# Values of batch 0 between its keys and its queries, and the engines around them

### Which function is being tuned?

```python
x = _layernorm(builder_state, g1, beta1)
base_n = _layernorm(base_state, g1, beta1)
x = residual + _mha(x, base_n, W_qkv, b_qkv, W_o, b_o)      # softmax attention, queries from x, keys and values from base_n
residual = x
xn = _layernorm(x, g2, beta2)
U = (xn @ W_in.T + b_in) @ Bmat
def step(s, u_t):
    s = jax.nn.silu(s @ A.T) + u_t
    return (s, s)
_, states = jax.lax.scan(step, zeros, U.transpose(1, 0, 2))  # 256 steps in sequence
x = residual + einsum('tbs,sh->bth', states, Cmat)
return x + (program_probs.mean(axis=1) @ W_prog.T + b_prog)[:, None, :]
```

### What was edited?

The projection of the values of batch 0 moves between its keys and its queries, and the transposition of batch 1's context between the values and the queries; the transposition of batch 1's states moves ahead of the first scores. The loads of the weights, the list of banks and ScalarE's list follow that order. VectorE normalises the states of batch 1, which GpSimd did, and ScalarE copies the queries of batch 0 out of PSUM, which VectorE did. The products that raise the clock are 13 instead of 11, three more stand behind the first transposition, and they write another PSUM unit.

```diff
-        singles = [("context", 0), ("keys", 0), ("x", 0), ("queries", 0), ("context", 1), ("values", 0), ("keys", 1), ("x", 1),
+        singles = [("context", 0), ("keys", 0), ("x", 0), ("values", 0), ("context", 1), ("queries", 0), ("x", 1), ("keys", 1),
...
             sp.dma_start(wkv[:, :, 0:H], wkvT[:, :, 0:H]).then_inc(wk_in, 16)
+            sp.dma_start(wkv[:, :, H:2 * H], wkvT[:, :, H:2 * H]).then_inc(wv_in, 16)
+            load_c(1)
             sp.dma_start(wq[:], wqT).then_inc(wq_in, 16)
-            load_c(1)
-            sp.dma_start(wkv[:, :, H:2 * H], wkvT[:, :, H:2 * H]).then_inc(wv_in, 16)
             load_x(1)
...
                     deviations(b, 0, x_moments[b], x_rstd[b])
-                    normalise(x_in, b, 0, x_rstd[b], x_normed[b])
+                    if b > 1:
+                        normalise(x_in, b, 0, x_rstd[b], x_normed[b])
...
             states(0)
+            keep_values(0)
             context(1)
-            keep_values(0)
+            queries(0)
+            states(1)
             keys(1)
-            states(1)
             queries(1)
...
             state_statistics(1)
-            dve.wait_ge(q_psum, 1)
-            for g in range(NG):
-                last = dve.tensor_scalar(qT[0][:, g], bank_of("queries", 0)[:, g], bq[:, g:g + 1], None, ALU.add)
-            last.then_inc(q_done, 1)
+            normalise(x_in, 1, 0, x_rstd[1], x_normed[1])
             context_statistics(2)
...
-                    pe.matmul(bank[0][:, 0, 0:P], ident[:], ident[:], start=True, stop=True)
+                    pe.matmul(unit[2][:, 0, 0:P], ident[:], ident[:], start=True, stop=True)
...
-                transposes(x_in, b, halves, x_normed[b], b < 1).then_inc(xT_psum, 1)
+                transposes(x_in, b, halves, x_normed[b], b < 2).then_inc(xT_psum, 1)
...
-            raise_clock(11)
+            raise_clock(13)
             context_transposed(0)
+            raise_clock(3)
             keys(0)
             x_transposed(0)
+            project_values(0)
+            context_transposed(1)
             queries(0)
-            context_transposed(1)
-            project_values(0)
+            x_transposed(1)
             scores(0, 0)
             keys(1)
-            x_transposed(1)
             scores(0, 1)
```

### What did one profiled run look like?

One profiled execution on the slowest core, in us unless ns is written; L12 is line 12 of the kernel. 1 busy time (PEld: TensorE's weight loads), 2 busy tenths in 40 slices (PEclk: granted clock), 3 DMA queues, 4 the chain that ended last, 5 costly groups with the idle time before them and its releaser, 6 DMA issues.

```text
span 206.8 us, 8172 instructions; the slowest of 8 cores (202.1 to 206.8 us)
## 1 busy us (share of the span) xinstructions
PE 195.8 (95%) x3720; PEld 121.8 (59%) x3720; DVE 68.3 (33%) x188; ACT 79.6 (38%) x316; POOL 35.2 (17%) x45
## 2 busy tenths in 40 slices
PE   7589999999998899999999999999999999999991
PEld 7367777786786567566556556556646546433331
DVE  3654677234729422333223124113214113200000
ACT  2121447766571753333333333333333333333330
POOL 2216579930000110201102001101100200200000
PEclk9857999999999999999999999999999999999999
DMA  4999500000000000001000000001000000000000
GB/s 116 240 325 234 108 5 0 0 3 0 5 3 3 0 6 3 3 3 29 3 3 29 3 5 29 3 3 30 3 3 29 3 3 29 3 3 27 3 0 25
DMA packets 5714, 6.85 MB, mean 33 GB/s; under 512 B 496, under 2 KB 5168, under 8 KB 5680
## 3 DMA queue, kind: packets, MB, share of 16 engines
q1 hardware_dynamic: 5392, 6.19, 11.3%
q10 hardware_dynamic: 288, 0.14, 0.3%
HBM read 5.28 MB, written 1.05 MB: 31 GB/s over the span
## 4 chain that ended last, share of the span: by engine, by line
PE 90%; DMA 2%; DVE 2%; ACT 2%; issue 1%; SPq 0%; DVEq 0%; ACTq 0%
PE unit L889 33%; PE unit L1093 12%; PE bank L838 6%; PE bank L726 5%; PE bank L714 5%; PE unit L749 4%; PE unit L768 4%; PE bank L896 4%; PE unit L920 4%; PE bank L735 4%; DMA x_in<-in_x 2%; PE unit L931 2%; PE bank L882 2%; PE bank L693 2%; PE unit L772 1%
## 5 line engine op out<-in xcount | busy, mean ns | idle before, releaser
L889 PE MATMUL unit<-packed 128*32 128x192 f32 (+3 forms) x510 | 111.5, 313 | 0.0
L465 ACT ACTIVATE yu<-unit 64x4 f32<-64x4 f32 x255 | 43.6, 171 | 84.3 <-PE unit L1093 84.3
L1093 PEld LDWEIGHTS unit<-yu,packed 128*32 128x32 f32 x1020 | 36.8, 108 | 58.1 <-ACT yu L465 50.1
L1093 PE MATMUL unit<-yu,packed 128*32 128x4 f32 x1020 | 59.2, 183 | 0.1
L889 PEld LDWEIGHTS unit<-packed 128*32 128x32 f32 x510 | 42.6, 110 | 0.0
L838 PE MATMUL bank<-v_aug,probs_exp 128*32 128x33 f32 x896 | 31.6, 202 | 0.0
L341 POOL TENSOR_TENSOR rstd<-rstd,minus_half 128x1 f32<-128x1 f32 x8 | 4.4, 554 | 115.9 <-DVE rstd L624 115.9
L504 DVE TENSOR_REDUCE neg_max<-unit 128x4 f32<-128x1024 f32 x16 | 18.9, 1220 | 4.2 <-PE unit L749 3.7
L838 PEld LDWEIGHTS bank<-v_aug,probs_exp 128*32 128x32 f32 x896 | 19.8, 110 | 0.2 <-issue 0.2
L397 ACT ACTIVATE probs_exp<-unit 128x1024 f32<-128x1024 f32 x16 | 15.8, 1023 | 5.9 <-PE unit L772 5.9
L920 PE MATMUL unit<-packed,oT 128*32 128x128 f32 x224 | 12.3, 281 | 0.0
(11 more groups left out here) (119 smaller groups left out, 200.5 us busy)
## 6 DMA issues: line engine op xcount, KB each, us to landing
x_in<-in_x SPq DMA_DIRECT2D x4, 256.0 KB, 8.2
resid<-in_x SPq DMA_DIRECT2D x4, 256.0 KB, 10.5
out<-out_sb SPq DMA_DIRECT2D x8, 128.0 KB
c_in<-in_ctx SPq DMA_DIRECT2D x3, 256.0 KB, 8.6
packed<-in_pack SPq DMA_DIRECT2D x1, 736.0 KB, 10.8
wkv<-in_wkvT SPq DMA_DIRECT2D x2, 256.0 KB, 7.4
wq<-in_wqT SPq DMA_DIRECT2D x1, 256.0 KB, 6.9
prob_in<-in_ctxb_2048x SPq DMA_DIRECT2D x1, 256.0 KB, 8.1
```

Of the source, the lines that this page charges most:

```text
L465: act.activation(yu[0:S, t // TO, :, t % TO], z_bank, ACT.Silu).then_inc(y_ready, 1)
L889: pe.matmul(clock_bank[:, 0:columns], aT2[:, 0:HD], woT[:, 0, 0:columns], start=True, stop=True, tile_position=(0, P - HD))
L1093: z = pe.matmul(z_bank[HD * i:HD * i + HD], aT2[:, HD * i:HD * i + HD], yu[:, (t - 1) // TO, :, (t - 1) % TO], start=True, stop=True, tile ...
```

### How long did it take before?

| | |
|---|---|
| Time, median of 3 runs | 208.68 us (207.26 to 208.97) |
| Profiled execution, its own time | 208.57 us |
| Its span on the slowest core (core 7) | 206.8 us |
| Spans of all eight cores | 202.1 to 206.8 us |
| TensorE busy on core 7 | 195.8 us, 95% |
| VectorE, ScalarE, GpSimd busy | 68.3, 79.6, 35.2 us |
| Mean granted TensorE clock of cores 0 to 7 | 0.997, 0.989, 0.998, 0.995, 0.995, 1.000, 0.998, 0.974 |
| TensorE time by granted clock, core 7, 8.5 to 18 us | 0.50 in all three stretches looked at |

### What was predicted before the run?

TensorE on the slowest core was taken to bound the kernel. With 3.7 us off core 7, 203.2 us on the slowest core plus 1.8 above the span gave 205.0 us, between 203.7 and 207.6.

### Faster or slower?

New time over old: 0.989, so faster.

| | before | after |
|---|---|---|
| Median of 4 executions each | 208.0 us (207.26 to 208.97) | 205.7 us (205.62 to 205.99) |
| Ratio, 95% interval | | 0.989, 0.9845 to 0.9936 |
| Profiled execution, its own time | 208.57 us | 205.71 us |
| Spans of its eight cores | 202.1 to 206.8 us | 202.3 to 203.6 us |

The kernel became 2.3 us faster. The quick cores did not: the quickest ended at 202.1 us before and at 202.3 after. What went is the slow end of the spread. These are the spans and mean granted TensorE clocks of three cores after the change; they answer to the earlier trace rows.

A forecast was written before the change was run, and what follows sets the result against it.

The forecast's parts named there:

- That the clock would stay up on the slowest core: Start of core 7: longer products ahead of the context wait keep TensorE's clock up, minus 3.7 us, ending near 203.1.
- the slowest core's 4.7 us lag: First scores begin at 21.14 us on core 7 against 16.43 on core 2, the whole difference of their spans.
- late data: Ahead of core 7's first scores: about 1 us of the 4.71 us difference comes from data arriving late.
- the wait of 1.57 us: Core 7's TensorE wait for the normalised context after its clock-raising products; forecast to shrink to about 1.1 us.
- That the new order gains about nothing on a core whose clock holds: Before first scores: values fill the states' wait, eviction waits appear; scores start about 0.5 us later, next transposition saves 0.5.
- the transposition that is already done: The next transposition, forecast to take 0.5 us, no longer stands behind the first scores.
- VectorE's normalising: States of batch 1: 0.73 us for the pair against 2.42 on GpSimd, making the earlier transposition possible.
- the slowest span: Whole run of the slowest core: forecast 203.2 us after the change.
- what the measured time has above the slowest span: Measured time beyond the slowest core's span: forecast 1.8 us.
- the 0.2 us allowed: Start of the kernel: the added products may push the first keys back by 0.2 us.
- The strongest way to the other side: Remaining 1.1 us wait drops one core's clock in most executions, values at half speed too: 208.5 us; no separate chance given.

### Why was the prediction right, and where its sizes were off?

**The main cause.** The kernel became 2.3 us faster, 208.0 to 205.7, because TensorE's clock no longer falls to 1.2 GHz on some of the eight cores around their waits for the first data, and the slowest core sets the time. The extra multiplications of the identity do this: two more ahead of the first transposition and three behind it, with everything else as before, gave 205.88 us, ratio 0.9909 (0.9866 to 0.9951). The new order with VectorE normalising but without them gave 207.76 us, ratio 0.9986 (0.9946 to 1.0025), with a mean clock under 0.99 on at least one core in each of ten executions. Counted by core and execution, a mean granted clock under 0.99 appeared in 50 of 216 cases of the kernel before, in 2 of 80 with the products alone, and in none of 64 of the changed kernel; a span over 204 us, which also catches falls that the mean clock misses and long waits, in 98 of 216, 6 of 80 and none of 64.

**That the clock would stay up on the slowest core: right.** The prediction took 3.7 us of the slowest core's 4.7 us lag for the lower clock and the last 1 us for late data, and said that the longer run of products shortens the wait of 1.57 us to 1.1 and keeps the clock. After the change the slowest core waited 1.07 us for its context and kept the clock: keys in 1.97 us instead of 3.75, granted clock 1.00 where it was 0.50. The span of the slowest core fell from 206.8 to 203.6 us, where 203.1 to 203.2 was forecast. The Trainium skill, page "TensorE: Matmul & The Clock Gate", section "Part 1: The HAM clock gate", says that the throttled state is the default and that activity releases it. The traces agree as far as they go: idle stretches of 1.57 us (kernel before), 1.30 (three products behind), 1.90 (products alone) and 2.15 us (GpSimd normalising) were followed by matmuls that ran slow for at least part of their time, and filling idle stretches with products that serve nothing made the falls rare. But an idle stretch alone doesn't decide it: in the changed kernel one core waited 1.42 us and kept the clock.

**That the new order gains about nothing on a core whose clock holds: right.** The values fill the wait for the states, and the evictions of keys, values and queries become waits of 0.59, 0.41 and 0.59 us. Between the first keys and the first scores a core needs 8.78 us where it needed 8.38. From the first scores to the end it needs 185.3 to 185.5 us on seven of eight cores, where 185.7 to 186.1 was needed before: 0.3 of the 0.5 us that the prediction gave for the transposition that is already done, as TensorE now waits 0.35 us for the maxima of the scores. The fastest core ended at 202.1 us before and 202.3 after.

**What the order's part was: not seen.** The prediction counted the order as neutral and missed the case in which the second context comes late. In the old order the queries need an eviction that VectorE does behind the statistics of that context. With the products alone one core waited 1.90 us there for this reason and lost the clock for the queries (3.05 us instead of 1.97), another waited 2.55 us; the executions spread from 205.31 to 207.12. In the new order the values run in that time, and eight executions of the whole change lay between 205.62 and 205.99, with no core over 204 us, where the products alone had one in five of ten executions. The order also limits a fall where the products are left out: the slowest core ended at 205.9 us at most, where the kernel before reached 207.5. The median gain from the order beside the products, 0.1 to 0.2 us, is within what can't be told apart; the shorter spread is clear.

**VectorE's normalising: right as a condition; that the clock hangs on it was not seen.** The prediction called it what makes the earlier transposition possible. With GpSimd normalising these states (2.43 us for the pair) and the rest of the change in place the transposition waited 2.15 us on one core, the clock fell again, and the kernel took 207.52 us; in the two of ten executions in which no core fell it took 205.7, as the changed kernel does. The Trainium skill, page "GPSIMD Engine Reference", section "4.1 Engine selection", advises VectorE for elementwise work and puts such work with one tensor input at about line rate on GpSimd. Here GpSimd is far from even with VectorE: 2.43 us against 0.73 on VectorE for the same pair of 128x256 tiles, 3.3 times as long, and the measurement decides.

**The size.** 205.0 us was forecast and 205.7 measured, a gain of 2.3 us against the 208.0 of four executions, or 3.0 against the 208.68 of the first three, instead of 3.7. Two terms were too small, and together, 0.35 and 0.4 us, they are the whole miss.

The first is the slowest span: 203.55 us in the median of four executions, not 203.2. The path itself was sized well. With the context at 7.42 us, 1.57 from there to the keys, 8.78 to the first scores and 185.4 to the end, a core ends near 203.2 us. But the prediction let the latest context be that of the profiled execution before. After the change one core had its context at 7.87 us and ended at 203.5, and the slowest had it at 7.54 and took 185.7 us from its first scores, 0.35 more than its neighbours; what cost it that is not known. The added products are not the reason. They did hold back early cores by more than the 0.2 us allowed: on one the context was ready at 6.41 us and the transposition began at 7.22. That core ended at 203.0 and did not set the time.

The second is what the measured time has above the slowest span: 2.2 us (median of the four), not 1.8 as before. It was 2.2 in the three kernels compared in which VectorE normalises batch 1's states (the change, its repeat, and the new order without the products) and 1.8 in all others, also in the changed kernel with GpSimd normalising. So the 0.4 us goes with that move; the traces don't show where it is spent. The prediction put it at nothing.

The reference moved as well: the kernel before gave 206.4 to 209.4 us beside the experiments, so 208.68 of three executions was a little on the high side, and the measured gain depends by half a microsecond on that draw.

**The strongest way to the other side** was that a remaining wait of 1.1 us still drops the clock on one core in most executions, for 208.5 us. It didn't happen on any of eight cores in eight executions of the whole change, though cores waited up to 1.42 us. The danger was real: with only the two products ahead, or only the three behind, a mean clock under 0.99 stood in 5 and 7 cases of 80, and the kernel took 206.62 and 206.33 us.

### What carries over to other kernels?

On a program of eight cores look at the spread of the cores before the mean: a stage that is quick on seven cores and slow on one costs its full length. In the start of a kernel, where TensorE waits for loads and evictions, dummy products are cheap as long as they fill idle time, and it pays to put them ahead of each wait, also behind the first piece of real work (two ahead gave 0.6%, three behind 0.8%, both 0.9%). They do hold back a core whose data is early, here by 0.8 us, which is free only while another core is later. When an order is changed, ask of each new neighbour which slow engine or load it waits for: a wait of about 2 us costs its length and may cost half speed for the stage behind it as well (after 1.90 us it did, after 2.04 it didn't).

### What was not expected of the hardware?

- Equal waits don't give equal clocks. In one execution of the kernel with three products behind the first transposition two cores waited 1.30 and 1.29 us for the same step; one ran six passes in 1.49 us and its keys in 2.38, the other in 0.83 and 1.97. A wait of 2.04 us ahead of the queries had no fall behind it (only two products more ahead), one of 0.91 us, with 0.81 us more before the keys, had one (new order without the added products). So a single profile can't say whether a wait is safe; the share over many executions and cores can (50 of 216 against 2 of 80).
- The granted clock of a window can miss a fall. One core showed 1.00 over a stretch in which its keys took 3.75 us, the same time as on a core with 0.50 shown. The Trainium skill, page "TensorE: Matmul & The Clock Gate", section "Seeing it yourself", warns that these clock events have been seen to be unreliable; here the duration of a known matmul group was the better witness. In that kernel, the new order without the added products, the spans over 204 us (32 of 80) found more late cores than the mean clock did (21 of 80).
- The gap between the measured time and the slowest span depends on the kernel. It was 2.2 us in every kernel in which VectorE normalises batch 1's states and 1.8 in every kernel in which GpSimd does. So a change can shorten the slowest span by 0.5 us (204.1 with the products alone, 203.55 with the whole change, medians) and show little of it in the time. Nothing in the traces explains the 0.4 us, and it stays open.
